# Interleaving the scores and the values of an attention step on TensorE

### What does this kernel compute?

```python
x = x + attn_a(layernorm(x))   # q, k, v through 64-wide latents, then softmax(q k^T / 8) v, then fco
x = x + ffn(layernorm(x))      # gelu(h w1 + b1) w2 + b2, 4096 wide
x = x + attn_b(layernorm(x))   # full w_qkv, softmax(q k^T / 8) v, then w_proj
x = x + ffn(layernorm(x))
```

### What does the change do?

In each step the values of the first chunk move from behind both chunks' scores to between them. No matmul is added or removed.

```diff
                     if s + 2 not in (512, 1024):
                         pe_scores(pe, s + 2)
+                    pe_values(pe, s)
+                    if s + 2 not in (512, 1024):
                         pe_scores(pe, s + 3)
-                    pe_values(pe, s)
                     pe_values(pe, s + 1)
```

### What does the profiler show before the change?

The page is one execution under the profiler, slowest core; times in us unless marked ns, Lnnn a source line. Parts: engine busy times, 40 slices in busy tenths (PEclk is TensorE's granted clock), DMA queues, the critical chain, the costliest instruction groups (busy, mean ns, idle before and its releaser), DMA issues.

```text
span 2475.3 us, 33082 instructions; the slowest of 8 cores (2469.8 to 2475.3 us)
## 1 busy us (share of the span) xinstructions
PE 2177.9 (88%) x10160; PEld 836.8 (34%) x10160; DVE 994.0 (40%) x1400; ACT 1419.0 (57%) x1564; POOL 209.9 (8%) x361
## 2 busy tenths in 40 slices
PE   3576889998989989998898688889999999999799
PEld 1222224333333333432343222224333433333344
DVE  5677660446413464135503134460345134323410
ACT  2276764765636756575231277774886587568230
POOL 0000000011200012000201311100100010000000
PEclk8699999999999999999999899999999999999999
DMA  8043644684342343322544733314434443443234
GB/s 192 1 86 77 136 95 145 154 176 148 102 145 77 103 155 105 122 92 96 154 145 140 223 111 122 104 65 136 141 128 136 149 143 123 156 142 98 82 125 134
DMA packets 78532, 307.08 MB, mean 124 GB/s; under 512 B 12000, under 2 KB 12128, under 8 KB 76384
## 3 DMA queue, kind: packets, MB, share of 16 engines
q1 hardware_dynamic: 46032, 163.64, 21.2%
q0 software_dynamic: 29072, 132.93, 20.0%
q10 hardware_dynamic: 3264, 8.39, 1.0%
HBM read 296.26 MB, written 59.77 MB: 144 GB/s over the span
## 4 chain that ended last, share of the span: by engine, by line
PE 73%; DVE 10%; issue 8%; ACT 7%; DMA 1%; POOL 0%; DVEq 0%; ACTq 0%; SPq 0%; POOLq 0%
PE F L707 18%; PE F L723 17%; PE S L541 9%; PE PO L556 9%; PE PO L557 7%; ACT PB L739 6%; PE F L658 5%; DVE TMP L928 3%; PE F L669 2%; PE F L684 2%; PE F L694 1%; DVE ST L1026 1%; PE F L586 1%; PE F L580 1%; DVE OC L856 1%
## 5 line engine op out<-in xcount | busy, mean ns | idle before, releaser
L739 ACT ACTIVATE PB<-S,EB 128x1024 bf16<-128x1024 f32 x512 | 536.2, 1112 | 197.2 <-PE S L543 185.0
L739 ACT ACTIVATE PB<-S,EBB 128x1024 bf16<-128x1024 f32 x512 | 537.5, 1111 | 109.1 <-PE S L543 108.6
L723 PE MATMUL F<-HID,WR 128*128 128x512 bf16 x2048 | 485.7, 379 | 2.1 <-ACT HID L819 2.1
L707 PE MATMUL F<-XN,WR 128*128 128x512 bf16 x2048 | 452.5, 383 | 16.8 <-DVE XN L930 11.5
L541 PE MATMUL S<-QT,KB 64*128 64x512 bf16 x1024 | 349.5, 388 | 107.6 <-ACT PB L739 91.4
L556 PE MATMUL PO<-PB,VR 128*128 128x512 bf16 x1024 | 400.1, 391 | 14.5 <-DVE OC L856 9.7
L557 PE MATMUL PO<-PB,VR 128*128 128x512 bf16 x1024 | 395.9, 387 | 0.0
L543 PE MATMUL S<-QT,KB 64*128 64x512 bf16 x1024 | 353.5, 392 | 0.0
L819 ACT ACTIVATE HID<-F,bcols 128x512 bf16<-128x512 f32 x256 | 175.6, 687 | 258.5 <-PE F L707 258.4
L707 PEld LDWEIGHTS F<-XN,WR 128*128 128x128 bf16 x2048 | 201.0, 98 | 266.9 <-issue 31.2
L723 PEld LDWEIGHTS F<-HID,WR 128*128 128x128 bf16 x2048 | 199.4, 98 | 244.5 <-issue 6.3
(11 more groups left out here) (114 smaller groups left out, 1457.2 us busy)
## 6 DMA issues: line engine op xcount, KB each, us to landing
WR<-w_b SPq DMA_DIRECT2D x256, 512.0 KB, 4.0
WR<-wqkv_b SPq DMA_DIRECT2D x48, 512.0 KB, 4.9
VR<-vb_h POOLq DMA_DIRECT2D x32, 768.0 KB, 4.9
w_b<-w POOLq DMA_DIRECT2D x32, 512.0 KB, 6.2
KB<-kb_h POOLq DMA_DIRECT2D x32, 512.0 KB, 4.7
KB<-ka_h POOLq DMA_DIRECT2D x24, 512.0 KB, 5.1
xs_h<-XR POOLq DMA_DIRECT2D x4, 2048.0 KB, 9.3
XR<-xs_h POOLq DMA_DIRECT2D x4, 2048.0 KB, 11.0
```

Of the source, the lines that this page charges most:

```text
L707: t = pe.matmul(ps[:, :], w[:, o:o + 128], chunk(XN, dc), start=(dc == 0), stop=(dc == 7))
L723: t = pe.matmul(ps[:, :], w[:, o:o + 128], chunk(HID, uc), start=(uc == 0), stop=(uc == 31))
L739: act.activation(PB[:, (s % 4) * 1024:(s % 4) * 1024 + 1024], SB[s % 2][:, :], AF.Exp, bias=(EB if u < 4 else EBB)[:, col:col + 1], scale= ...
```

### How long did it take before?

| what | value |
|---|---|
| time, median of 3 runs | 2476.54 us (2475.66 to 2513.03) |
| profiled execution: time, span of its slowest core | 2476.37 us, 2475.3 us |
| TensorE busy, share of the span | 2177.9 us, 88% |
| ScalarE busy; its exps (L739) | 1419.0 us, 57%; 536.2 + 537.5 us in 1024, 1112 and 1111 ns each |
| chain that ended last: TensorE, VectorE, ScalarE | 73%, 10%, 7% |
| TensorE idle before score matmuls (L541) until an exp, whole span | 91.4 us in 162 |
| the same, 120 to 400 us / 1500 to 1700 us | 18.6 us in 39 / 27.0 us in 44 |
| TensorE idle before first value matmuls (L556) until the copy of `PO` | 9.7 us |
| TensorE busy in 400 to 500 / 1500 to 1700 / 1700 to 1900 / 1900 to 2100 us | 98.46 of 100 / 169.15 of 200 / 196.93 of 200 / 196.55 of 200 us |

### What happened to the run time?

Change in run time: +1.3%.

The changed kernel takes 2509.22 us (median of 4 runs, 2507.61 to 2511.78), the kernel before 2476.59 us beside it: a ratio of 1.0134, 95% interval 1.0114 to 1.0154, so 1.3% slower. Ratios here compare runs in the chip's fast state alone, while a median can take in a slow run, so the two can differ a little. The profiled execution has a span of 2509.2 us on its slowest core, core 1, as before. The granted TensorE clock of that core averages 0.965 against 0.964, so the clock is no part of the difference.

The account below looks back on a forecast made before the run. TensorE, 98% busy, was taken to bound the last attention stretch, where spacing of matmul starts counts. Terms of +7, +22, 0 and +5 us summed to about +30 us: 2506 us, 1.2% slower, range 2478 to 2540.

Parts of the forecast that it names:

- the added passage between score matmuls on 64-row tiles and full-array matmuls: Between scores and full-array matmuls: each passage costs some 0.09 us more than a plain start; four a step, not two.
- a step without waits: First scores to queued matmuls, last attention stretch: from 1.41 us to 1.59, 0.18 us more per step.
- Filled waits: Value matmuls fill the wait before second scores: a 1 us gap saves about 0.45 us, a 0.39 us gap comes out equal.
- the opening and the fifth of the eight query tiles: The opening and the stretch from 1500 us, with most waits, were said to about cancel: 0 in the sum.
- The first values of a head pair hold up the second scores: At head pairs' starts: first values wait 0.23 us earlier for the copy of PO and hold up second scores, some 5 us.
- The last three query tiles: Last attention stretch, 170 steps: half pay 0.18 us, half nearly nothing to 0.18; 15 to 30 us, +22 in the sum.
- tiles 2 to 4: 400 to 1200 us, 172 steps: a loss of 7 us, from steps that pay against waits that give back.
- the 22 and 15 of the forecast: 400 to 1200 us: 123 steps pay 0.18 us each, 22 us; waits in 49 steps return at most some 15 us.
- many steps of the last stretch would lose almost nothing: Last stretch: steps whose second scores come after 0.39 us instead of 0.23 come out equal; half lose nearly nothing to 0.18.
- The way in which the time could have ended not slower: Whole kernel: 162 waiting steps return their full 0.45 us (-73 us) against 0.18 in the rest (+63 us), giving 2467 us.

### Why was the prediction right?

The forecast was 2506 us, slower by about 30 us; measured were 2509.22 us, slower by about 33. The direction and the mechanism hold. That the size came so close is partly luck: losses that the forecast had about 11 us too small met a gain of about 11 us that it had put at nothing.

A step here is two chunks of keys: two pairs of score matmuls (a pair runs two heads side by side, each on 64 rows of the array) and four value matmuls on the full array.

- **The main cause is the added passage between score matmuls on 64-row tiles and full-array matmuls.** The old order has two a step, the new one four. The prediction put a passage at 0.31 us from start to start against 0.22 for a plain one, and a step without waits at 0.18 us more. After the change such a step shows 0.31 to 0.32 at three places, and 1.62 us from first scores to queued matmuls where it had 1.41: 0.21 us more. Over the whole kernel, the 261 steps in which the second scores had followed the first within 0.3 us lost 57.3 us, 0.22 each; the size was a little low. That the change of tile shape is the reason is shown by two pairs of runs. With the new order in all but the first step of each head pair the kernel took 2496.02 us, 16.7 slower than before. With the same two orders but scores on all 128 rows (this adds up the products of both heads and so computes something else), no passage changes the tile shape, and the new order was 27.2 us faster (2504.85 against 2532.08); scores to values fell to 0.22 us. The Trainium skill says on its page "TensorEngine Tiling (Array Packing)", section Key Properties, that changing the tiling mode drains TensorE. The trace fits this, though it doesn't show the draining itself: the extra 0.1 us stands at each change of shape in the steps read, and at no other place in them.
- **Filled waits pay back where they stand in the path.** In the new order two value matmuls run while the second scores wait for an exp. The prediction let the opening and the fifth of the eight query tiles about cancel, without a sum. This is the term that was most wrong: the new order in the fifth tile alone made the kernel 0.57% faster (2463.57 against 2479.28 us), with a lead of 12.9 us at the end of that tile that was kept to the end. In the changed kernel the waits of scores for exps in 1430 to 1620 us fell from 33.1 us to 11.9.
- **The first values of a head pair hold up the second scores.** These values need VectorE's copy of `PO`, the buffer in which the pair before added up, to be done, and they stand ahead of the second scores in the new order. The prediction said some 5 us. With scores on all 128 rows, where no passage changes the tile shape, giving first steps the new order too made the kernel 11 us slower (1.0148 against 1.0105 times the kernel before). With the 64-row tiles the wait for that copy rose from 9.7 to 36.6 us; if the hold is worth 11 us there too, less than half of that rise was on the path.
- **The stretches.** The last three query tiles were forecast to lose about 22 us and lost 27.1; tiles 2 to 4 were forecast at about 7 and lost 17.8. In both, first steps of head pairs have a large part in the difference: set step against step, they lost 8 to 9 us in each stretch, passages and hold together. In tiles 2 to 4 the steps without a late second score lost 22 us and those with one gave back 13, near the 22 and 15 of the forecast. That many steps of the last stretch would lose almost nothing also held: in 65 of 170 the second scores had come about 0.39 us behind the first, and such a step read in the trace takes 2.54 us before and 2.58 after. So losses of about 45 us against 34 forecast met gains of 11 against none.
- **The way in which the time could have ended not slower**, every wait giving back its full 0.45 us, needed waits of about 1 us in all of 162 places. They averaged 91.4 / 162 = 0.56 us. The late second scores of the kernel before gave back 44 us and not 73, three quarters of it in 63 steps with a gap of 0.9 us or more; of the eight tiles, only the fifth won.

What stays open: the passage was not added by itself, without moving any wait, so its price comes from the spacings, the step-by-step sums and the runs with scores on all 128 rows. And whether the 0.1 us is time to empty the array or a weight load that comes too late (see the last section) was not tried.

### What carries over to other kernels?

Count the changes of tile shape in TensorE's stream as you count matmuls: with starts 0.22 us apart, one of 0.1 us is worth half a matmul, and an order that groups matmuls of one shape is worth keeping where TensorE bounds. Fill a wait only in the stages that have it: the same reordering won 13 us in the one tile where scores waited most for exps and lost some 45 in six tiles where most steps had little to fill. When work moves ahead in an in-order queue, look at what it waits for: values moved forward carried their wait for a copy to the scores behind them. And read spacings beside idle time: a wait of 0.16 us didn't show as idle here, because a matmul's record (0.38 us) is longer than the spacing of starts (0.22 us).

### What did the hardware show beside that?

With four passages a step, running two heads side by side on 64-row tiles saves nothing. A step with four queued matmuls took 2.58 us from first scores to the next (2020.30 to 2022.88), and 2.59 us with the scores as full-array matmuls one after the other (2031.78 to 2034.37): what the concurrent pairs save, two starts of 0.22 us, goes into four passages of about 0.1. The whole kernels agree: with the new order in every step the time was 1.0134 times the kernel before with 64-row tiles and 1.0148 times with full-array scores, and the intervals overlap. In the old order the kernel with side-by-side pairs was 2532.08 - 2479.28 = 53 us faster, at a mean granted clock of 0.964 against 0.971 on the slowest core.

Weight loads were not ahead at a change of tile shape. From 1700 to 2300 us of the changed kernel the loads for scores and for the first values behind them, which all stand at such a change, start within 0.04 us of their own matmul. With scores on all 128 rows (the new order but in first steps) 302 of 318 loads for the same values start 0.21 or 0.22 us ahead of it, with the matmul before. A load takes 0.09 to 0.10 us, much like what a passage costs, but no run parts the two.
